# Order loads issued together, two pairs scaled on VectorE, and TensorE's batch attention as a loop

**Profiler page.** How to read it: one execution, slowest core, us unless ns; L and a number is a source line. 1 busy time by engine, 2 the same in 40 slices (tenths; PEclk the granted TensorE clock), 3 DMA queues, 4 the chain that set the end, 5 groups by cost and what they waited for, 6 DMA issues and landing times. The chain is left out here.

```text
span 1417.2 us, 112362 instructions
## 1 busy us (share of the span) xinstructions
PE 1135.6 (80%) x51042; PEld 817.0 (58%) x51042; DVE 1021.1 (72%) x2587; ACT 741.2 (52%) x1468; POOL 761.5 (54%) x625
## 2 busy tenths in 40 slices
PE   3510597999999999769789999999999996244998
PEld 2400234676666766523478888888888884042443
DVE  7999686999999999868546666666666663745341
ACT  4810134666666666423457777777777773423330
POOL 4120034999999999511357777777777761110120
PEclk9855699999999999979889999999999997655999
DMA  7510472223223232166345555655556555002001
GB/s 210 169 30 4 70 148 55 72 74 76 70 73 74 72 75 61 42 127 137 90 112 149 142 148 141 149 142 149 145 143 148 139 140 110 0 4 60 1 0 30
DMA packets 94788, 133.98 MB, mean 95 GB/s; under 512 B 19708, under 2 KB 87896, under 8 KB 94680
## 3 DMA queue, kind: packets, MB, share of 16 engines
q1 hardware_dynamic: 83208, 106.03, 31.6%
q10 hardware_dynamic: 8944, 15.69, 5.1%
q0 software_dynamic: 2528, 11.01, 2.4%
HBM read 41.62 MB, written 4.26 MB: 32 GB/s over the span
## 5 line engine op out<-in xcount | busy, mean ns | idle before, releaser
L1043 POOL TENSOR_TENSOR probs<-exps,point_inv 128x480 f32<-128x480 f32 x352 | 357.9, 1037 | 153.6 <-DVE point_inv L1295 140.9
L980 POOL TENSOR_TENSOR shared<-sorted_rows,centre 128x960 f16<-128x960 f32 x170 | 322.1, 1895 | 14.2 <-DMA centre<-feats_scratch 13.9
L1213 PE MATMUL outs<-probsT,room 128*32 128x30 f32 x16896 | 227.8, 198 | 17.8 <-issue 17.0
L1067 ACT ACTIVATE room<-ps_mapped 128x512 f32<-128x512 f32 x352 | 205.6, 594 | 66.7 <-PE ps_mapped L1181 66.7
L1213 PEld LDWEIGHTS outs<-probsT,room 128*32 128x32 f32 x16896 | 197.3, 110 | 42.9 <-issue 35.5
L1074 ACT ACTIVATE probsT<-ps_probsT 128x512 f32<-128x512 f32 x352 | 189.3, 587 | 56.6 <-PE ps_probsT L1191 55.5
L1191 PE MATMUL ps_probsT<-ident,probs 128*128 128x128 f32 x1408 | 193.1, 281 | 29.3 <-issue 26.6
L1282 DVE TENSOR_REDUCE row_max<-scores 128x32 f32<-128x320 f32 x176 | 84.4, 480 | 161.8 <-PE scores L1159 161.8
L1159 PE MATMUL scores<-by_head,apart_points 128*30 128x40 f16 x16896 | 184.3, 186 | 12.2 <-issue 6.9
L1159 PEld LDWEIGHTS scores<-by_head,apart_points 128*30 128x30 f16 x16896 | 161.1, 92 | 40.1 <-ACT apart_points L1105 18.6
L1191 PEld LDWEIGHTS ps_probsT<-ident,probs 128*128 128x128 f32 x1408 | 154.3, 143 | 42.1 <-issue 31.8
(11 more groups left out here) (340 smaller groups left out, 1426.0 us busy)
## 6 DMA issues: line engine op xcount, KB each, us to landing
by_head<-shared SPq DMA_DIRECT2D x704, 60.0 KB, 2.0
twice<-shared SPq DMA_DIRECT2D x258, 120.0 KB
ordered<-orders_scratch SPq DMA_DIRECT2D x28, 512.0 KB, 8.9
twice<-shared ACTq DMA_DIRECT2D x94, 120.0 KB, 2.4
centre<-feats_scratch SPq DMA_DIRECT2D x36, 128.0 KB
sorted_rows<-in_L_ffn_down_wq POOLq DMA_DIRECT2D x4, 896.0 KB, 4.8
centre<-feats_scratch ACTq DMA_DIRECT2D x28, 128.0 KB
sorted_rows<-in_L_ffn_gate_wq POOLq DMA_DIRECT2D x4, 768.0 KB, 5.3
```

Of the source, the lines that this page charges most:

```text
L980: ins = eng.tensor_tensor(vectors[:, n % VSLOTS].rearrange("p (s c j) -> p s c j", s=STRIPS, j=WIN), unit_rows(sorted_rows, n), unit_centr ...
L1043: gp.tensor_tensor(probs[:, n % 2, groups, 0:BLK].rearrange("p b (q j) -> p b q j", q=TRI), exps[:, n % 2, groups].unsqueeze(2).broadcast_ ...
L1067: sc.activation(mapped[:, n % 2, k * PER_MAP:(k + 1) * PER_MAP, :], ps_mapped[k % 2][:].rearrange("p (b o) -> p b o", o=O), ACT.Copy).then ...
L1213: ins = mm(outs[slot][go * O + oh * C:go * O + (oh + 1) * C, gh * DATA + e * BLK:gh * DATA + (e + 1) * BLK], mapped[:, slot, strip * SUBS ...
```

**Timings so far.**

| | before |
|---|---|
| median of 3 runs | 1417.81 us (1417.56 to 1418.24) |
| the profiled execution | 1418.98 us, span 1417.2 us |
| TensorE matmuls busy | 1135.6 us, 80% |
| VectorE busy | 1021.1 us, 72% |
| granted TensorE clock, mean | 0.905 |
| gather of layer 0 | 155.3 to 228 us |
| gather of layer 1, its end | 690 us |
| second layer's end and the batch attention | 1200.4 to 1283.5 us |
| feed-forward | 1284.2 us to the end |

**Task.**

```python
# twice (layer 1 and 2): rows gathered by four sort orders, windows of 10, attention inside a window
neigh = gather(feats, inds)                       # (B, N, 10, C) for each of 4 orders
h = einsum('oc,bnkc->bonk', W_conv, get_graph_features(...))
h = lrelu(instance_norm(h, (2, 3)))               # scaling, then x if x > 0 else 0.2 x
feats_next = h.max(axis=-1)
...
h3 = einsum('oc,bcn->bon', W_conv3, concatenate([feats, feats1, feats2], axis=1))
x = x + lrelu(instance_norm(h3, (2,)))            # (16, 32, 512)
# attention between the 16 batches, at each of 512 positions
q = transpose(layernorm(x), (2, 0, 1))
prob = softmax(einsum('lnc,lmc->lnm', q, q) / sqrt(32), axis=-1)
x = x + transpose(einsum('lnm,lmc->lnc', prob, q), (1, 2, 0))
x = x + ffn(layernorm(x))
```

**Change tried.** The wait for batch 2's orders is taken out of the gather. The scaling of pairs 0 and 1 goes from ScalarE to VectorE, ahead of its bends. TensorE's four steps become a loop of two passes with two steps each; the first score stands before the loop, so the last pass computes a fifth score that nobody reads, for which ScalarE gives the missing signal by a one-element copy, and VectorE gives the first `said_ready` by a memset. Each weighing has a transposition of the identity into a scratch bank ahead of it.

```diff
@@ gather_windows, SyncE
                 load_orders(sp, g, ordered[:, b % ORDERS], b, order_in[b % ORDERS])
-                if b == early:
-                    sp.wait_ge(order_in[b], 16)
@@ finish_on_chip, TensorE
-            def score(i):
-                if i:
+            def score(i, parity, first=False):
+                if first:
+                    pe.wait_ge(first_stage_ready, 1)
+                else:
                     pe.wait_ge(values_ready, i)
-                if i:
                     pe.wait_ge(stage_ready, i)
-                else:
-                    pe.wait_ge(first_stage_ready, 1)
...
-                if i:
+                if not first:
                     pe.wait_ge(scores_read, i)
-                if i >= 2:
-                    pe.wait_ge(said_ready, GROUPS * (i - 1))
+                    pe.wait_ge(said_ready, i * GROUPS)
...
-            def weigh(i):
+            def weigh(i, parity):
                 pe.wait_ge(values_ready, i + 1)
                 pe.wait_ge(attnT_ready, i + 1)
+                nc.tensor.transpose(misc[:, 0:P], g["ident"][:], g["ident"][:])
...
-            score(0)
-            for i in range(STEPS):
-                if i + 1 < STEPS:
-                    score(i + 1)
-                weigh(i)
+            score(0, 0, first=True)
+            with pe.Fori(0, STEPS // 2) as i:
+                for parity in range(2):
+                    score(i * 2 + (parity + 1), 1 - parity)
+                    weigh(i * 2 + parity, parity)
@@ finish_on_chip, ScalarE
-            for pair in range(PAIRS):
+            for pair in range(OWN_PAIRS, PAIRS):        # OWN_PAIRS = 2
...
                 if i + 2 < STEPS:
                     make_stage(i + 2)
+                elif i + 2 == STEPS:
+                    sc.activation(q_away[0:1, 0, 0:1], q_away[0:1, 0, 0:1], ACT.Copy).then_inc(stage_ready, 1)
@@ finish_on_chip, VectorE
+            vec.memset(q_mean[:], 0.0).then_inc(said_ready, GROUPS)
...
             def bend(pair):
-                dve.wait_ge(normed_ready, pair + 1)
+                if pair < OWN_PAIRS:
+                    dve.wait_ge(own_normed, pair + 1)
+                else:
+                    dve.wait_ge(normed_ready, pair - OWN_PAIRS + 1)
...
+            for pair in range(OWN_PAIRS):
+                for gh in range(GH):
+                    ins = vec.tensor_scalar(hmax[:, pair, gh], hmax[:, pair, gh], shift[:, pair, gh:gh + 1],
+                                            rstd[:, pair, gh:gh + 1], ALU.subtract, ALU.mult)
+                ins.then_inc(own_normed, 1)
             for pair in range(PAIRS):
                 bend(pair)
```

More of the change, by code:

```diff
@@ L1476, in finish_on_chip @@
     ITS, GROUPS, PAIR = SPAN // 8, 4, 2
-    FOUR, ON_VECTOR = RT, 9
+    FOUR, ON_VECTOR, OWN_PAIRS = RT, 9, 2
     with ExitStack() as ctx:
@@ L1521, in finish_on_chip @@
         queries_ready, base_ready = sem("queries_ready"), sem("base_ready")
+        own_normed = sem("own_normed")
         shift_ready, q_ready, x_bent, x_added = sem("shift_ready"), sem("q_ready"), sem("x_bent"), sem("x_added")
@@ L1581, in _ @@
                 mm(sums[:, 3 + 2 * time], average[:], quarter_stats[:, :, 1], start=True, stop=True).then_inc(q_var_done, 1)
-            def score(i):
-                if i:
+            def score(i, parity, first=False):
+                if first:
+                    pe.wait_ge(first_stage_ready, 1)
+                else:
                     pe.wait_ge(values_ready, i)
-                if i:
                     pe.wait_ge(stage_ready, i)
-                else:
-                    pe.wait_ge(first_stage_ready, 1)
                 for run in range(ITS):
-                    ins = nc.tensor.transpose(turned[:, run, :], stage[:, i % 2, run * 8:(run + 1) * 8, :]
+                    ins = nc.tensor.transpose(turned[:, run, :], stage[:, parity, run * 8:(run + 1) * 8, :]
                                               .rearrange("p l b -> p (l b)"), g["ident"][:])
                 ins.then_inc(turned_ready, 1)
-                if i:
+                if not first:
                     pe.wait_ge(scores_read, i)
-                if i >= 2:
-                    pe.wait_ge(said_ready, GROUPS * (i - 1))
+                    pe.wait_ge(said_ready, i * GROUPS)
                 for quarter in range(4):
@@ L1604, in score @@
                             at = run * 8 + group * PAIR
-                            pair = stage[32 * quarter:32 * quarter + 32, i % 2, at:at + PAIR, :]\
+                            pair = stage[32 * quarter:32 * quarter + 32, parity, at:at + PAIR, :]\
                                 .rearrange("p l b -> p (l b)")
@@ L1618, in weigh @@
                             ins = mm(banks[32 * quarter:32 * quarter + 32, group, 256 + run * 32:256 + run * 32 + 32],
-                                     values[rows, i % 2, run, 32 * quarter:32 * quarter + 32],
+                                     values[rows, parity, run, 32 * quarter:32 * quarter + 32],
                                      attnT[rows, quarter, run, :], start=True, stop=True, skip_group_check=True)
```

**Effect.** Faster: a run takes 1.3% less time than it did.

| | before | after |
|---|---|---|
| median | 1418.03 us (4 runs) | 1399.45 us (1397.99 to 1402.26, 4 runs) |
| ratio | | 0.9871, 95% interval 0.9854 to 0.9889 |
| the profiled execution | 1418.98 us, span 1417.2 us | 1402.26 us, span 1400.4 us |

The kernel became 18.6 us faster. The two traces say in which stages; their spans differ by 16.8 us, as the traced execution of the changed kernel was the slowest of its four. A stage here runs from one fixed instruction to the next: a gather from its first orders load to the first matmul of the window attention behind it; the end of layer 2 from the first cast into `one_hot` to VectorE's copy of the first `stage`; the attention between the batches from there to the feed-forward's first VectorE instruction.

The account below looks back on a forecast made before the run. The prediction took TensorE to set the pace in the three places touched. Gathers 13 us, scalings 1.7 and attention 5 summed to 19.7, taking 1417.8 to 1398 us, range 1389 to 1410.

Parts of the forecast that it names:

- all three mechanisms: Earlier loads in two gathers 13 us, scalings divided between ScalarE and VectorE 1.7, TensorE's attention loop 5.
- The gathers: Two gathers: loads issued at once let batch 3 directly follow batch 2; 6.5 us for each layer, 13 in all.
- lets the gather be paced by TensorE after batch 3: Gathers: with the earlier loads TensorE sets the pace afterwards, so the gain stays; 6.5 us for each layer.
- The scalings: End of layer 2: four fewer scalings on ScalarE save 2.0 us, less the delay of VectorE's bends; 1.7 us.
- The attention: Attention between the batches: the loop's second pass loses its stalls, about 6 us, less the added transpositions; net 5 us.
- the stalls are instruction supply: Attention: TensorE's stalls with nothing to wait for, 2.55, 2.54 and about 2 us, look like instruction supply.
- The second pass: Attention loop on TensorE: the second pass should lose its instruction stalls, about 6 us.
- the stall of about 2 us: Attention before the change: about 2 us of TensorE stall, read as inside the score between the third and fourth weighings.
- the fifth score costs nothing: End of the attention: the extra score, 2.3 us after its last wait, fits into TensorE's 5.20 us wait for attnT.
- the first pass keeps its stalls: Attention loop on TensorE: the first pass keeps its stalls, while the second loses about 6 us.
- The way named as the strongest to the other side: Jump back refetches everything, some eight stalls of 2.5 us, and bandwidth-bound loads give nothing back: 1424 us; slower given 0.03.

**Why the prediction was right, and which of its terms were off.**

The main cause of the 18.6 us is that in the two gathers SyncE no longer waits for batch 2's orders to land before it issues batch 3's: with this one wait taken out alone the kernel took 1405.77 us against 1416.5, 10.7 us less, and the two gathers of the whole change are 4.3 and 5.8 us shorter. The divided scalings gave 2.0 us in the traces (they never ran alone), the loop about 3: alone it took 1413.65 us against 1416.5, and without it the rest of the change took 1405.85 us where the whole took 1402.51, with intervals that overlap. The prediction, 1398 us with a range of 1389 to 1410, held all three mechanisms; two of its terms were too large, one a little small.

The sum came out closer than its terms. In the two traces the three stages gave 15.9 us where 19.7 were forecast, the rest of the span 0.9, and the medians fell 1.8 us more than the two traced executions. That 1398 lies 1.5 us from 1399.45 is therefore in part luck.

The gathers were forecast to give 13 us: 7 from batch 3, perhaps one from batch 7, less for shared queues, in each of two. They gave 10.1 in these traces, 9.8 in a second trace of the whole change, and 12.2 with the wait alone taken out. Right: batch 3 follows batch 2 without the 4.61 us of standing, its 48 matmuls take 2.82 us and no longer 5.19, as the granted clock is 1.00 instead of 0.53, and batch 2's orders don't come later (163.75 us against 163.52). The term that was mis-sized is the one that lets the gather be paced by TensorE after batch 3, so that all of this stays. It is paced by the loads once more: in the first gather VectorE waits 3.64 us for batch 5's orders, TensorE 2.36, and the batch takes 4.46 us instead of 2.77, 4.1 us given back. These orders are issued behind the four centre loads, which take SyncE 6.26 us. The standing of 1.33 us ahead of batch 7, behind the weight scaling, is gone in this trace only because TensorE comes there later; in three others with the earlier orders it is there with 1.69 us. With the centre loads issued behind batch 5's orders this batch no longer waited, yet the kernel took 1400.94 us (1397.27 to 1404.93), no less. In its trace, of the slowest execution, TensorE stood 6.32 us before batch 2 for a block of its own instructions; why this block came late wasn't settled.

The scalings, forecast 1.7 us, measured 2.0 (the stage 41.1 to 39.1 us, and 39.2 in every other kernel that had them divided). VectorE's four take 1.38 us and delay nothing at the end, since VectorE catches up with ScalarE before the seventh pair; the whole of what ScalarE loses, 7.97 to 6.01 us, reaches the end.

The attention, forecast 5 us, measured 3.8 in the profile and 3 in the medians. Right: the stalls are instruction supply. With the loop written out, the same work stalls every 127 or 128 matmuls, which with their weight loads are about 256 instructions, and takes 46.8 us; as a loop it stalls four times in the first pass, 0.30 us at the jump and never in the second, and takes 39.0. At each of these stalls the trace has a transfer of instructions that starts 2.3 to 2.9 us before TensorE goes on, and in the second pass that queue has none. The second pass was forecast to give 6 us and gave 6.4: its first step fell from 11.00 to 7.06 us, its end from 11.34 to 8.90. One reading behind this term was misplaced: the stall of about 2 us lies not between the last two weighings but in the score ahead of the third:

```profile
1268.27 0.37 PE L1607 MATMUL mix_products<-stage 32*32 32x32 f32 x18 [1.74 <-issue]
```

Right too: the fifth score costs nothing, it ended at 1262.88 us and the last attnT came at 1263.08. The loop's body has about 1,100 instructions (four stretches of 128 matmuls, eight transpositions, eight mask matmuls and two more, each with its weight load), and the trace shows that it wasn't loaded again. The Trainium skill, page "Runtime: NRT & Kernel Launch", section "Instruction fetch mechanics", gives TensorE room for 2048 instructions, fetched in blocks of 256. The spacing of the stalls, and that the body isn't loaded again, agree with it. The same section calls the cost of a new block mostly hidden; here, in the attention, it was 1.3 to 2.6 us at every block end at which TensorE wasn't waiting for another engine anyway, but for one (0.4 to 0.7 us, inside the loop's third score), and the measurement decides.

The step that failed is that the first pass keeps its stalls: it got worse ones. Before, the first stall fell exactly between the first weighing and the next transpositions, and VectorE's next row maximum doesn't wait for it, so that this step took 6.55 us:

```profile
1253.69 1.11 PE L1591 MATMUL attn_turned<-ident,stage 128*128 128x128 f32 x4 [2.02 <-issue]
```

Now stalls fall 1 matmul before the end of the second score and 2 before the end of the first weighing. The weighing starts 5.95 us behind the row maximum instead of 4.90, 0.41 of this for the added transposition, and takes 2.07 us longer: 9.67 us, 3.1 lost, of which the next step gives 0.6 back. Written out, with the added transposition, the first stall is 1 matmul before the end of that weighing and the step took 9.24 us; without loop and transposition it is behind the weighing again (6.47 us in the run with orders and scalings alone). So 2.7 of the lost 3.1 us come without a loop, from where the ends of the blocks fall; that the one added transposition is what pushed the first of them into the weighing fits the counts, and wasn't tried alone. The block end in the second score is no extra one. The kernel before and the written-out one have a transfer of instructions there too, from 1246.84 and 1234.89 us, but 2.6 us behind its start TensorE is still waiting for attnT, until 1250.13 and 1237.91.

The way named as the strongest to the other side, the jump fetching everything again, didn't come: 0.30 us at the jump. The rest of the span is 0.9 us shorter, which no part of the change explains and which is less than the 4.3 us between the changed kernel's own executions.

**What to carry to other kernels.**

A stretch of an engine with hundreds of tiny instructions and "issue" waits at even distances points to the supply of its instructions, as here: count them between the waits, and see whether a wait falls a few instructions before a signal that another engine waits for; a loop whose body stays on the chip removed them from the second pass on, and shifting the code by one matmul moved them. Where one of several bulk loads is let go earlier, look for the next load that the engine will wait for, as it may take part of the gain; here that was the fifth batch's. Don't read the cause of a median from the trace of one execution that lies at the end of the spread. A wait of an issuing engine that only keeps loads in order is worth taking out when its consumer stands idle right behind it.

**What the runs showed of the hardware.**

- Instructions come in blocks of 16.4 KB (0.74 MB in 45 packets). In the attention TensorE stood 1.3 to 2.6 us at nearly every block end in code that it met for the first time, 127 or 128 matmuls apart, unless it was waiting for VectorE anyway; it went on 2.2 to 3.0 us after the start of the block's transfer in all eight traces. A loop of about 1,100 instructions ran its second pass without one.
- Where the blocks end was the same in all four traces with the loop, two of them of the same kernel (1, 2, 12 and 13 matmuls before the end of a score or weighing); the lengths of the stalls differ by some tenths of a microsecond, 0.38 to 0.66 us at the third of them.
- In the attention between the batches the granted TensorE clock was 0.50, 1.2 GHz, in the kernel before and in the changed one alike; TensorE was busy 19.2 of 42.8 us before and 24.1 of 39.0 after:

```profile
1241.50:1284.30 42.80, 19.18 (x1056) 16.28 (x1056) 19.75 (x42) 9.06 (x13) 5.36 (x4) 0.50 0.01 3
```

```profile
1228.10:1267.10 39.00, 24.12 (x1196) 19.13 (x1196) 19.76 (x41) 9.03 (x15) 5.36 (x4) 0.50 0.01 3
```

The first row is the kernel before, the second the whole change; behind the stretch and its length stand the busy times of TensorE's matmuls, its weight loads, VectorE, ScalarE and GpSimd, then the granted clock, the DMA engines' busy share and GB/s.

- A block of instructions can come late: one that starts between 120.6 and 156.3 us in seven traces started at 167.71 in the eighth, and TensorE stood 6.32 us with its operands ready.
- The kernels with the earlier orders spread over 3.6 to 7.7 us from run to run, the kernel before over 2.9 us in 13 executions and 4.2 in 7, the loop alone over 5.1 in 10. So a difference of 1 or 2 us can't be read from four runs.
